# B and C filtered on four column groups, C moved onto B's rows by TensorE, products on four row groups

### What is the reference?

```
DM, DIN, DST, NH, DCONV = 128, 256, 16, 4, 7
zxbcdt = u @ in_w.T
z   = zxbcdt[..., :DIN]
xBC = zxbcdt[..., DIN:DIN + CONV_DIM]               # CONV_DIM = DIN + 2 * DST
xBC = silu(_causal_conv(xBC, conv_w, conv_b))       # 7 taps, each channel by itself
xs, Bm, Cm = xBC[..., :DIN], xBC[..., DIN:DIN + DST], xBC[..., DIN + DST:]
...
# forward scan (the backward one is the same on flipped steps)
h = dA_t * h + dBx_t[..., None] * B_t
y = einsum('bhpn,bn->bhp', h, C_t)
...
h = transpose(gelu(x @ w_down.T + b_down))
h = _hydra(_hydra(h))
```

### What was edited?

B and C of each sequence are filtered together by one matmul of 32 weight columns for each tap, and the four sequences go to the four column groups of the array, so that sequence b's B and C lie in partitions 32b to 32b + 31, C behind B. One activation applies Silu to all of it. TensorE multiplies by an identity that is shifted by 16 rows, which puts C on B's partitions, and ScalarE copies it into CP, which has a padding column at each end. The products of sequence b then use rows 32b to 32b + 15 of the array, and the two groups of sequences go to two PSUM banks, which VectorE masks in two operations instead of one. The gates are computed after the first x1 filter and the turn of C, before the products; on ScalarE their activation comes after the first x1 activation and the copy of C. The weights lose the 16 columns of padding between B and C.

```diff
-CROW = 32
-NBC = CROW + DST
+NBC = 2 * DST
...
-        BM, CP = sb("BM", [DST, NB, L]), sb("CP", [DST, NB, L + 2])
+        BC, CP = sb("BC", [P, L]), sb("CP", [P, L + 2])
...
+        GM_PS = XT_PS
...
-            def reaching_products(y):
+            def reaching_products(y, g):
 
                 dve.wait_ge(gm_filled, y + 1)
-                V.tensor_tensor(GM[:, :, :, :], F_PS[:, 0:GROUPS * WAYS * L].rearrange("p (g w l) -> p g w l", w=WAYS, l=L),
-                                REACH.unsqueeze(1).broadcast_to([P, GROUPS, WAYS, L]), ALU.mult).then_inc(gm_made, 1)
+                V.tensor_tensor(GM[:, g, :, :], GM_PS[g][:, 0:WAYS * L].rearrange("p (w l) -> p w l", l=L), REACH, ALU.mult).then_inc(gm_made, 1)
...
-                if y == 0:
-                    act.wait_ge(consts_made, PADS_MADE)
                 act.wait_ge(bc_filled, y + 1)
-                for g in range(GROUPS):
-                    b, c = (slice(g * L + at, g * L + at + DST) for at in (0, CROW))
-                    A.activation(BM[:, of(g), :].rearrange("p b l -> p (b l)"), BC_PS[b, 0:GT], ACT.Silu, bias=small("cbias", FT)[b, :])
-                    A.activation(CP[:, of(g), 1:L + 1], by_step(BC_PS[c, 0:GT]), ACT.Silu, bias=small("cbias", FT)[c, :]).then_inc(bc_made, 1)
-                act.wait_ge(z_filled, y + 1)
-                A.activation(SZ[:, :, :].rearrange("p k n -> p (k n)"), Z_PS[:, :], ACT.Silu).then_inc(z_made, 1)
+                A.activation(BC[:, :], BC_PS[:, 0:L], ACT.Silu, bias=small("cbias", FT)).then_inc(bc_made, 1)
...
                 second_part(0)
+                if y == 0:
+                    act.wait_ge(consts_made, PADS_MADE)
+                act.wait_ge(c_turned, y + 1)
+                A.copy(CP[0:P - DST, 1:L + 1], BC_PS[0:P - DST, L:2 * L]).then_inc(c_placed, 1)
+                act.wait_ge(z_filled, y + 1)
+                A.activation(SZ[:, :, :].rearrange("p k n -> p (k n)"), Z_PS[:, :], ACT.Silu).then_inc(z_made, 1)
                 act.wait_ge(conv_step, TAPS * (y + 1))
                 A.activation(XS[:, 0, :], CONV[:, :], ACT.Silu).then_inc(xs_made, 1)
...
-            def filtered(outs, first, rows, y, groups, lo=0, hi=TAPS):
-
-                for k in range(lo, hi):
-                    for out, g in zip(outs, groups):
-                        last = mm(by_step(out)[:, :, k:], TAPW[:, TAPS - 1 - k, first:first + rows], U[:, y, of(g), 0:L - k], start=k == 0, stop=k == TAPS - 1,
+            def filtered(out, y, g):
+
+                for k in range(TAPS):
+                    last = mm(by_step(out)[:, :, k:], TAPW[:, TAPS - 1 - k, 0:P], U[:, y, of(g), 0:L - k], start=k == 0, stop=k == TAPS - 1,
+                              skip_group_check=True)
+                return last
+
+            def states_filtered(y):
+
+                for k in range(TAPS):
+                    for b in range(NB):
+                        last = mm(BC_PS[b * NBC:(b + 1) * NBC, k:L], TAPW[:, TAPS - 1 - k, P:], U[:, y, b, 0:L - k], start=k == 0, stop=k == TAPS - 1,
                                   skip_group_check=True)
-                return last
+                last.then_inc(bc_filled, 1)
+
+            def turn_c(y):
+
+                pe.wait_ge(bc_made, y + 1)
+                mm(BC_PS[0:P - DST, L:2 * L], IDENT[:, DST:P], BC[:, :], start=True, stop=True).then_inc(c_turned, 1)
 
             def products(y):
-                pe.wait_ge(bc_made, GROUPS * (y + 1))
-                for b in range(NB):
-                    g, rows = b // GB, slice(b % GB * L, (b % GB + 1) * L)
-                    for way in range(WAYS):
-                        at = (g * WAYS + way) * L
-                        last = mm(F_PS[rows, at:at + L], BM[:, b, :], CP[:, b, 2 * way:2 * way + L], start=True, stop=True)
+                pe.wait_ge(c_placed, y + 1)
+                if y == 1:
+
+                    pe.wait_ge(low_made, 2)
+                for way in range(WAYS):
+                    for b in range(NB):
+                        g, rows, at = b // GB, slice(b % GB * L, (b % GB + 1) * L), way * L
+                        states = slice(b * NBC, b * NBC + DST)
+                        last = mm(GM_PS[g][rows, at:at + L], BC[states, :], CP[states, 2 * way:2 * way + L], start=True, stop=True)
                 last.then_inc(gm_filled, 1)
...
-                filtered([BC_PS[g * L:g * L + NBC, 0:GT] for g in range(GROUPS)], P, NBC, y, range(GROUPS)).then_inc(bc_filled, 1)
-                gates(y)
+                states_filtered(y)
                 for g in range(GROUPS):
                     if g == 1:
+                        turn_c(y)
+                        gates(y)
                         products(y)
-                    filtered([X1_PS[g][:, 0:GT]], 0, P, y, [g]).then_inc(x1_filled[g], 1)
+                    filtered(X1_PS[g][:, 0:GT], y, g).then_inc(x1_filled[g], 1)
...
-                if g == 1:
-
-                    pe.wait_ge(gm_made, y + 1)
-                elif y == 1:
-
-                    pe.wait_ge(low_made, 2)
+                pe.wait_ge(gm_made, GROUPS * y + g + 1)
```

More of the change, by code:

```diff
@@ L256, in program @@
         conv_step, bc_made, x1_made, xs_made, z_made = sem("conv_step"), sem("bc_made"), sem("x1_made"), sem("xs_made"), sem("z_made")
+        c_turned, c_placed = sem("c_turned"), sem("c_placed")
         gs_step, gh_made, x1_filled, xt_filled, seg_filled = sems("gs_step"), sems("gh_made"), sems("x1_filled"), sems("xt_filled"), sems("seg_filled")
@@ L375, in _ @@
                 rstd(0, t)
-            pool.memset(CP[:, :, 0:1], 0.0)
-            pool.memset(CP[:, :, L + 1:L + 2], 0.0).then_inc(consts_made, 1)
+            pool.memset(CP[:, 0:1], 0.0)
+            pool.memset(CP[:, L + 1:L + 2], 0.0).then_inc(consts_made, 1)
             def base(t):
@@ L695, in scaled_products @@
             def scaled_products(y, g):
-                dve.wait_ge(gm_made, y + 1)
+                dve.wait_ge(gm_made, GROUPS * y + g + 1)
                 V.tensor_tensor(GH[:, g, :, :, :], *sizes_and_products(g), ALU.mult).then_inc(gh_made[g], 1)
@@ L752, in _ @@
                     decays(y, g)
-                reaching_products(y)
+                for g in range(GROUPS):
+                    reaching_products(y, g)
                 scaled_products(y, 0)
@@ L1509 @@
     in_w, conv_w, conv_b = np.asarray(L0_attn_hy_in_w), np.asarray(L0_attn_hy_conv_w)[:, 0, :], np.asarray(L0_attn_hy_conv_b)
-    def bc_rows(w):
-        pad = np.zeros((CROW - DST, *w.shape[1:]), w.dtype)
-        return np.concatenate([w[:DST], pad, w[DST:]])
-    def column(v):
-        return np.pad(v, (0, P - len(v)))[:, None]
     def rows(v):
         return np.broadcast_to(np.asarray(v).reshape(1, -1), (P, np.asarray(v).size))
-    bx, bbc = conv_b[:DIN].reshape(FT, P), bc_rows(conv_b[DIN:])
     smalls = {
-        "conv0": conv_w[:P], "cbias": np.concatenate([bx.T, column(np.concatenate([np.pad(bbc, (0, L - NBC)), bbc]))], axis=1),
+        "conv0": conv_w[:P], "cbias": np.concatenate([conv_b[:DIN].reshape(FT, P).T, np.tile(conv_b[DIN:], NB)[:, None]], axis=1),
         "drow": rows(L0_attn_hy_D), "fcd": chunked(np.asarray(L0_attn_hy_fcD_w).T).reshape(P, FT * NH), "normw": np.asarray(L0_attn_hy_norm_w).reshape(FT, P).T,
@@ L1534 @@
         "wa": chunked(np.concatenate([np.asarray(L0_attn_w_down), np.asarray(L0_ffn_A).reshape(NMID, E), np.asarray(L0_ffn_Wr)]).T),
-        "inw": np.ascontiguousarray(np.concatenate([in_w[:2 * DIN], bc_rows(in_w[2 * DIN:2 * DIN + 2 * DST]), in_w[2 * DIN + 2 * DST:]]).T),
-        "taps": np.ascontiguousarray(np.concatenate([conv_w[P:DIN], bc_rows(conv_w[DIN:])]).T.reshape(-1)),
+        "inw": np.ascontiguousarray(in_w.T),
+        "taps": np.ascontiguousarray(conv_w[P:].T.reshape(-1)),
         "owt": chunked(np.asarray(L0_attn_hy_out_w).T),
```

### Where does the old version spend its time?

One profiled execution on the slowest core, in us unless ns is written; L12 is line 12 of the kernel. 1 busy time (PEld: TensorE's weight loads), 2 busy tenths in 40 slices (PEclk: granted clock), 3 DMA queues, 4 the chain that ended last, 5 costly groups with the idle time before them and its releaser, 6 DMA issues.

```text
span 275.5 us, 5379 instructions; the slowest of 8 cores (273.7 to 275.5 us)
## 1 busy us (share of the span) xinstructions
PE 243.5 (88%) x2164; PEld 162.0 (59%) x2164; DVE 104.6 (38%) x318; ACT 82.9 (30%) x225; POOL 31.4 (11%) x101
## 2 busy tenths in 40 slices
PE   0389999998789779879999998999999899999992
PEld 0378556655455546545566655656655589999650
DVE  0622121242133214111433443243141468859752
ACT  1004122121113131111121121122311257776562
POOL 7200000000000000000000001300000195000000
PEclk9999999999999999998999999999999999999998
DMA  6999999999999999999999999999999980000004
GB/s 169 304 331 326 331 333 350 333 328 340 332 339 337 347 323 347 333 335 340 347 333 352 328 343 339 343 333 343 333 339 324 296 256 26 2 2 1 2 1 152
DMA packets 8520, 75.59 MB, mean 274 GB/s; under 512 B 1072, under 2 KB 1328, under 8 KB 3504
## 3 DMA queue, kind: packets, MB, share of 16 engines
q1 hardware_dynamic: 8496, 75.26, 81.9%
HBM read 74.20 MB, written 1.05 MB: 273 GB/s over the span
## 4 chain that ended last, share of the span: by engine, by line
DMA 50%; PE 43%; DVE 2%; ACT 2%; issue 1%; SPq 1%; ACTq 0%
DMA K<-ctx 37%; PE CT_PS L1074 15%; DMA WA<-wa 10%; DMA X<-x 3%; PE S_PS L1304 2%; PE CT_PS L1199 2%; PE S_PS L1099 2%; PE CTX_PS L1138 2%; PE GEN_PS L1304 1%; PE GEN_PS L1160 1%; ACT XN L1022 1%; PE PT_PS L1112 1%; PE CTX_PS L1146 1%; DVE STATS L451 1%; PE C_PS L1104 1%
## 5 line engine op out<-in xcount | busy, mean ns | idle before, releaser
L1074 PE MATMUL CT_PS<-K,KEYW 128*64 128x256 f32 x1024 | 125.3, 387 | 12.9 <-DMA K<-ctx 12.3
L1074 PEld LDWEIGHTS CT_PS<-K,KEYW 128*64 128x64 f32 x1024 | 71.2, 138 | 48.2 <-issue 15.0
L491 DVE TENSOR_REDUCE NEGMAX<-S_PS 128x1 f32<-128x257 f32 x32 | 13.5, 420 | 92.7 <-PE S_PS L1099 92.7
L875 ACT ACTIVATE PR<-S_PS,NEGMAX 128x257 f32<-128x257 f32 x32 | 15.3, 477 | 98.4 <-DVE NEGMAX L491 98.4
L868 ACT COPY CT<-CT_PS 128x256 f32<-128x256 f32 x32 | 12.0, 374 | 48.0 <-PE CT_PS L1074 48.0
L412 POOL COPY PL<-PR 128x1 f32<-128x1 f32 x32 | 5.9, 184 | 179.6 <-DVE PR L501 175.5
L1099 PE MATMUL S_PS<-CT,QB 128*128 128x257 f32 x64 | 21.7, 421 | 0.1
L1099 PEld LDWEIGHTS S_PS<-CT,QB 128*128 128x128 f32 x64 | 9.6, 190 | 9.9 <-issue 9.6
L1138 PE MATMUL CTX_PS<-PT,C 128*64 128x64 f32 x256 | 14.5, 234 | 0.0
L1112 PE MATMUL PT_PS<-CONSTS,PR 128*128 128x128 f32 x64 | 14.0, 300 | 0.0
L1112 PEld LDWEIGHTS PT_PS<-CONSTS,PR 128*128 128x128 f32 x64 | 6.5, 141 | 12.5 <-issue 8.8
(11 more groups left out here) (272 smaller groups left out, 284.6 us busy)
## 6 DMA issues: line engine op xcount, KB each, us to landing
K<-ctx SPq DMA_DIRECT2D x25, 2048.0 KB, 25.8
K<-ctx SPq DMA_DIRECT2D x12, 1024.0 KB, 23.6
K<-ctx SPq DMA_DIRECT2D x4, 512.0 KB, 24.1
X<-x SPq DMA_DIRECT2D x1, 1024.0 KB, 7.4
QUERYW<-queryw SPq DMA_DIRECT2D x1, 1024.0 KB, 10.9
out<-XN SPq DMA_DIRECT2D x4, 256.0 KB, 2.5
WA<-wa SPq DMA_DIRECT2D x1, 784.0 KB, 28.0
TAPB<-taps SPq DMA_DIRECT2D x1, 616.0 KB, 23.0
```

The source lines that it names most:

```text
L491: V.reduce_max(NEGMAX[:, i % 2:i % 2 + 1], S_PS[i % 2][:, 0:NKV], AX.X, negate=True).then_inc(max_made, 1)
L875: A.activation(PR[:, i % 2, :], S_PS[i % 2][:, 0:NKV], ACT.Exp, bias=NEGMAX[:, one], scale=1.0, accum_out=SUMS[:, one]).then_inc(exp_made, 1)
L1074: last = mm(CT_PS[i % 2][c * LKV:(c + 1) * LKV, 0:KMAIN], WKV[:, e, :], K[:, i % SLOTS, e, c, :], start=e == 0, stop=e == EC - 1)
```

### How fast was the old version?

| | |
|---|---|
| median of 3 runs | 277.23 us (276.83 to 277.4) |
| the profiled execution's own time | 277.27 us |
| its span on the slowest core | 275.5 us |
| spans of the 8 cores | 273.7 to 275.5 us |
| mean granted TensorE clock of the cores | 0.988 to 0.999 |
| TensorE busy, 228.5 to 246.0 us | 17.42 of 17.50 us |
| TensorE busy, 246.0 to 262.0 us | 15.76 of 16.00 us |
| TensorE busy, 262.0 to 275.5 us | 8.46 of 13.50 us |
| VectorE busy, 246.0 to 262.0 us | 12.95 us |
| ScalarE busy, 246.0 to 262.0 us | 9.61 us |

### What did the forecast say?

The prediction took TensorE to bound both mixer layers: 0.45 us saved by the filter and 0.36 by the products, less 0.12 for turning C, is 0.7 us a layer, 1.4 us in two, giving 275.8 us, range 274.7 to 277.1.

### Did it help?

About level: a run takes 0.48% less time than it did.

In nine runs each the changed kernel took 276.83 us (median) and the kernel before 277.4 us. Three runs of the changed kernel, with a lower clock on one die, and two of the kernel before took 281.3 us or more and are left out of the comparison; the others have medians of 276.28 and 277.37 us and give a ratio of 0.9952, with a 95% interval of 0.993 to 0.9974. On 277.4 us that is 1.3 us less (0.7 to 1.9). The profiled execution took 276.28 us, with a span of 274.5 us on its slowest core.

A forecast was written before the change was run, and what follows sets the result against it.

The forecast's parts named there:

- TensorE bounds both layers, so a saving counts twice.: Both mixer layers: waits run through TensorE almost unbroken, so its saving counts twice, 1.4 us, if no other engine falls behind.
- The filter would save 0.45 us a layer, at an estimated 20 ns for each of 56 records.: Filter of B and C on four column groups: 1.15 us instead of 1.60, at 20 ns a record.
- The prediction's warning: Filter of B and C: without column-group overlap, 56 records at 41 ns take 2.3 us, about 278.2 us total; slower: chance 0.08.
- The products would save 0.36 us a layer.: Products on four row groups: 0.3 us instead of 0.66, nearer the 17 ns of the 64 by-head records.
- The turn of C would cost 0.12 us.: TensorE's move of C onto B's partitions: adds about 0.12 us a layer.
- The hand-overs would hide.: Between TensorE and ScalarE: B and C ready before C's turn, the copy of C hidden behind the longer gates.
- VectorE would lose 0.2 us and its slack would just hold.: VectorE's masks: two pieces rather than one of 0.42 us, about 0.2 us more, with slack that just holds.
- The predicted time was 275.8 us.: Whole kernel: 275.8 us, range 274.7 to 277.1; chance of faster 0.79, no change 0.13, slower 0.08.

### Why was the prediction right?

The main cause: TensorE is the engine that sets the end through both mixer layers, and the filter of B and C now runs its matmuls on four column groups side by side, 0.88 us a layer instead of 1.60. (A column group is 32 of the array's 128 columns; each group filters one sequence.) With the filter alone put back on two pieces of 64 columns, the first layer took 16.15 us, against 15.45 with four and 16.20 in the kernel before.

**TensorE bounds both layers, so a saving counts twice.** Right. The layers shrank by 0.74 and 0.77 us, 1.51 together, where 1.4 was predicted; the timed runs give 1.3 us, with an interval of 0.7 to 1.9.

**The filter would save 0.45 us a layer, at an estimated 20 ns for each of 56 records.** The mechanism was right and the term too small: it saved 0.72 us, at 0.88/56 = 16 ns. The estimate was pushed up by the products of before, whose 16 records share one row group (32 of the array's 128 rows) and cost 41 ns each, read as a price that every short record pays. It isn't: with the products put back on one row group, and nothing else changed, they took 0.61 us, 38 ns a record, instead of 0.39. Nor is sharing rows by itself what costs: the filter's records all use every row and pass at 16 ns. What fits these rows is how many places of the array take turns: 46 ns with one, 38 with two, 24 (the products) and 16 (the filter) with four. This is argued and not shown, as the records differ in width too. The prediction's warning, 2.3 us if column groups on the same rows didn't overlap, named a cost that can be had, by the order of the loops: with the seven taps of one sequence issued in a row the same 56 records took 2.58 us, and the kernel came out at 1.0107 of the time before. The changed kernel has the sequence innermost. The Trainium skill, "TensorE: Matmul & The Clock Gate", Part 3, says that small matmuls whose outputs start at different multiples of 32 partitions land in separate column groups and run concurrently; the trace agrees, with 16 ns a record against 46.

**The products would save 0.36 us a layer.** A little too large: they saved 0.27, at 24 ns a record, not the 17 ns of the 64 records of the results by head, which was taken as the pace. Sixteen records leave less room to reach that pace; this is argued, not shown.

**The turn of C would cost 0.12 us.** Nearly right: 0.15 to 0.18.

**A step that the sum left out.** It took the neighbours' times as fixed. A full-width matmul that follows a stretch of small ones is dearer. The gates took 1.06 us right behind the filter of B and C and 0.92 behind the turn, and the first x1 filter 1.55 behind the gates and 1.75 behind the filter of B and C. The new order moved this from the gates to the x1 filter and cost 0.06 us net. TensorE's weight loads show where the time goes, in the kernel before and in the changed one:

```profile
249.35 1.75 PEld L1304 LDWEIGHTS S_PS<-U,TAPW 128*128 128x128 f32 x14
...
247.89 1.64 PEld L1303 LDWEIGHTS S_PS<-U,TAPW 128*128 128x128 f32 x14
```

Behind the gates the first load for x1 starts 0.22 us ahead of its matmul, which starts at 249.57; behind the filter of B and C the load and the matmul both start at 247.89. One such load takes 0.19 us, so what is lost is about one load that nothing hides. The Trainium skill, "TensorEngine Tiling (Array Packing)", section Key Properties, says that a change of tiling mode drains the array; the trace agrees, with 0.14 to 0.20 us for such a passage. With this the layer's sum closes: -0.72 - 0.27 + 0.16 + 0.06 = -0.77 us. Against the predicted terms the filter gave 0.27 us a layer more, while the products gave 0.09 less, the turn cost 0.04 more and this step 0.06. That 1.4 stood so close to 1.5 is in part luck: these errors cancelled.

**The hand-overs would hide.** Right, and the later gates are what hides them. B and C were ready 0.55 us before the turn, and the copy of C ended 0.56 us before the gates. With the gates put back ahead of the x1 filter, TensorE waited for ScalarE's x1 activation and copy, and the first layer was 0.40 us longer.

**VectorE would lose 0.2 us and its slack would just hold.** The slack held, and the loss was smaller: 0.48 us for two masks instead of 0.42 for one. VectorE's last product with the decays ended 0.77 us earlier, because in the kernel before it had waited 0.53 us for TensorE's transposes ahead of its skip factors and 0.23 us for ScalarE's decays, and doesn't any longer. ScalarE was busy 8.63 us in the second layer instead of 9.65, and that gave nothing, as it is not in the chain there. Nor did the 56 KB less of tap weights: the layers began at 229.35 us before and 229.70 us after, as medians of the 8 cores (228.24 to 229.93 and 227.92 to 230.56).

**The predicted time was 275.8 us.** The median of all nine runs, 276.83, is 1.0 us above it, and that of the six runs behind the ratio, 276.28, is 0.5 above it. The saving by the ratio is 1.3 us of the 1.4 predicted.

### What carries over to other kernels?

Where a stretch is bound by TensorE and its matmuls fill only part of the array, spread them over column groups and row groups, and make the group the innermost loop: the same 28 matmuls (56 records) took 0.88 us with the groups taking turns and 2.58 us with one group after another. If the spread layout puts results on the wrong partitions, a small matmul with a shifted identity can move them, and its hand-over is free as long as other TensorE work of that length, here the gates, stands between it and what needs it. Don't read a pace per record off another set of small matmuls without asking how many places of the array those take turns on.

### What did the runs show of the hardware?

- Records in f32 with 128 rows, 32 weight columns and 58 to 64 moving elements pass at 16 ns each when four column groups take turns, and at 46 ns when one group has seven taps in a row.
- Sixteen product records take 0.39 us on four row groups and 0.61 us on one, with the order and the banks the same.
- Full-width matmuls behind a stretch of small ones cost 0.14 to 0.20 us more than behind full-width ones, whichever they are: the cost stayed with the passage when the gates and the x1 filter changed places. For the x1 filter the first weight load, 0.19 us, started 0.22 us ahead of its matmul behind the gates, and not ahead of it behind the small matmuls.
